# SyncE's loads of a graph network's second layer in another order, kept one-hots a block ahead

### Which function is being tuned?

```python
def _L1_gnn_ref(atom_features, bond_features, pair_indices, kernel, bias):
    bond_mats = (bond_features @ kernel + bias).reshape(E, d, d)
    neigh = atom_features[pair_indices[:, 1]]
    msgs = jnp.einsum('eij,ej->ei', bond_mats, neigh)
    return jax.ops.segment_sum(msgs, pair_indices[:, 0], num_segments=atom_features.shape[0])

edge_index = jnp.stack([src, dst])
edge_index_t = jnp.stack([src, dst], axis=1)
x = _layernorm(x + _L0_gnn_ref(x, edge_index, L0_gnn_W_tp, L0_gnn_weight, L0_gnn_bias), axis=-1)
x = _layernorm(x + _L1_gnn_ref(x, edge_attr_16, edge_index_t, L1_gnn_kernel, L1_gnn_bias), axis=-1)
```

### What was edited?

In each step of the second layer SyncE now issues nodes and edge parts for the block after next first, then the kept one-hots of the next block instead of the running one, each chunk when the scatter before it in its buffer has ended, with masks and table windows after the first chunk and the raw features after the second. The kept one-hots of block 0 and the masks of blocks 0 and 1 are issued before the wait for the table; a buffer of constants that shares memory with the one-hots moves to its end.

```diff
-        kb = hflat[:, 0:2 * (C + 1) * LO * C]...
+        kb = hflat[:, NK * CM * HI - 2 * (C + 1) * LO * C:]...
...
                 for i in range(2):
                     load_masks(i, r * NB + i, i)
+
+                sp.wait_ge(s_ytabh, (C // 2 + 1) * 16)
+                sp.wait_ge(s_ytabl, (C // 2 + 1) * 16)
+                for i in range(2):
                     load_table(i, i)
 
             def step1(b, n, u, i, j, left):
                 z = L[1]
-                if i == 0:
-                    load_edges(n + 2, 2, u)
-                    load_raw(j + 1 if left >= U else 0, u + 1)
-                if i == 2:
-                    load_edges(n + 2, 1, u + 1)
-                if left >= 2:
-                    load_masks(b + 2, n + 2, (i + 2) % U)
-                    load_table(b + 2, (i + 2) % U)
+                load_nodes(b + 2 if left >= 2 else 1 - left, n + 2, (i + 2) % U)
+                load_edges(n + 2, (i + 2) % U, u if i == 0 else u + 1)
                 for k in range(NK):
-                    load_kept(b, n, k)
-                if i == 1:
-                    load_edges(n + 2, 0, u + 1)
-                load_nodes(b + 2 if left >= 2 else 1 - left, n + 2, (i + 2) % U)
+                    load_kept(b + 1 if left >= 1 else 0, n + 1, k)
+                    if k == 0 and left >= 2:
+                        load_masks(b + 2, n + 2, (i + 2) % U)
+                        load_table(b + 2, (i + 2) % U)
+                    if k == 1 and i == 0:
+                        load_raw(j + 1 if left >= U else 0, u + 1)
...
+            for k in range(2):
+                load_kept(0, 0, k)
+
             sp.wait_ge(s_yz, 1)
             ...
+            sp.wait_ge(s_yp, C // 2 + 1)
+            for k in range(2, NK):
+                load_kept(0, 0, k)
             sp.wait_ge(s_ones, U * 16)
             sp.wait_ge(s_pats, 32)
-            sp.wait_ge(s_ytabh, (C // 2 + 1) * 16)
-            sp.wait_ge(s_ytabl, (C // 2 + 1) * 16)
             sp.wait_ge(s_ready1, 1)
             over_passes(sp, L[1], first1, step1, last1)
```

More of the change, by code:

```diff
@@ L218, in bass_gnn_resnorm_two_layers @@
         kp = sb("kp", [128, 2, C + 1, C], F16)
-        kb = hflat[:, 0:2 * (C + 1) * LO * C].rearrange("p (k q l i) -> p k q l i", k=2, q=C + 1, l=LO)
+        kb = hflat[:, NK * CM * HI - 2 * (C + 1) * LO * C:].rearrange("p (k q l i) -> p k q l i", k=2, q=C + 1, l=LO)
         xt = sb("xt", [128, 2, A, NP], F16)
@@ L611, in _ @@
                 sp.wait_ge(L[1].nodes_in[i], cnt * (NJ * 16) + 16)
+                sp.sem_inc(s_sp_waits, 1)
+            for k in range(NK):
+                sp.wait_ge(L[1].kept_in[k], cnt * (NB * 16) + 16)
                 sp.sem_inc(s_sp_waits, 1)
```

### What did one profiled run look like?

The page is one execution under the profiler, slowest core; times in us unless marked ns, Lnnn a source line. Parts: engine busy times, 40 slices in busy tenths (PEclk is TensorE's granted clock), DMA queues, the critical chain, the costliest instruction groups (busy, mean ns, idle before and its releaser), DMA issues.

```text
span 882.7 us, 21208 instructions
## 1 busy us (share of the span) xinstructions
PE 722.2 (82%) x5170; PEld 431.4 (49%) x5171; DVE 736.8 (83%) x1659; ACT 681.1 (77%) x1148; POOL 35.2 (4%) x57
## 2 busy tenths in 40 slices
PE   1549999999999999946178878989887978989792
PEld 1526555555555555526145545545444544545451
DVE  5589999999999999996087978778787978779796
ACT  2279999999999999825087878678777867868770
POOL 2140000000000000102000000000000000000002
PEclk9999999999999999988579999999989999999997
DMA  3256767667766767515436465554646565565653
GB/s 114 69 175 231 247 225 241 237 223 243 239 222 227 251 230 231 191 48 159 126 105 179 138 181 152 152 159 136 182 114 181 134 167 152 138 178 139 176 141 94
DMA packets 97835, 152.88 MB, mean 173 GB/s; under 512 B 21016, under 2 KB 86749, under 8 KB 97810
## 3 DMA queue, kind: packets, MB, share of 16 engines
q1 hardware_dynamic: 95970, 146.96, 55.1%
q0 software_dynamic: 1840, 5.63, 2.3%
HBM read 93.33 MB, written 48.64 MB: 161 GB/s over the span
## 4 chain that ended last, share of the span: by engine, by line
PE 27%; DMA 10%; SPq 9%; DVE 7%; issue 5%; ACT 1%; ACTq 0%; DVEq 0%
PE ps L1281 20%; DMA hoh<-one_hots_kept 8%; PE ps L1270 5%; SPq L513 2%; SPq L502 2%; PE ps L1342 1%; SPq L526 1%; SPq L524 1%; DVE vst L1132 1%; DVE yq L1136 1%; DMA message_parts<-reg 1%; DVE reg L1167 1%; DVE vst L1054 1%; DMA raw<-in_edge_dram 1%; SPq L520 1%
## 5 line engine op out<-in xcount | busy, mean ns | idle before, releaser
L1281 PE MATMUL ps<-hoh,vst 125*128 125x392 f16 x3300 | 590.5, 335 | 71.7 <-DMA hoh<-one_hots_kept 51.4
L1281 PEld LDWEIGHTS ps<-hoh,vst 125*128 125x128 f16 x3300 | 313.4, 99 | 318.9 <-DMA hoh<-one_hots_kept 59.4
L742 ACT ACTIVATE habs<-iota_hi,nodes 125x392 f32<-125x392 f16 x594 | 343.4, 632 | 14.8 <-DVE nodes L1036 13.6
L752 ACT ACTIVATE hoh<-habs 125x784 f16<-125x784 f32 (+1 forms) x330 | 262.9, 797 | 22.1 <-PE ps L1281 22.1
L1048 DVE TENSOR_SCALAR hoh<-iota_hi,nodes 125x392 f16<-125x392 f16 x726 | 196.0, 317 | 3.5 <-ACT gparts L729 3.5
L1054 DVE TENSOR_TENSOR vst<-gparts,nodes 125x1280 f16<-125x1280 f16 x165 | 135.3, 820 | 0.0
L1054 DVE TENSOR_TENSOR vst<-mpart,nodes 125x1280 f16<-125x1280 f16 x165 | 135.0, 818 | 0.0
L1167 DVE TENSOR_TENSOR reg<-ps,reg 125x960 f32<-125x960 f32 x66 | 65.3, 990 | 80.8 <-ACT reg L765 80.2
L1270 PE MATMUL ps<-ywin,est 59*128 x825 | 76.4, 223 | 25.2 <-issue 25.1
L765 ACT COPY reg<-ps 125x960 f32<-125x960 f32 x66 | 53.6, 812 | 40.6 <-PE ps L1270 40.0
L1270 PEld LDWEIGHTS ps<-ywin,est 59*128 59x128 f16 x825 | 57.8, 94 | 55.3 <-issue 47.2
(11 more groups left out here) (174 smaller groups left out, 281.9 us busy)
## 6 DMA issues: line engine op xcount, KB each, us to landing
one_hots_kept<-hoh SPq DMA_DIRECT2D x165, 196.0 KB, 3.9
hoh<-one_hots_kept SPq DMA_DIRECT2D x165, 196.0 KB, 5.4
reg<-dst_scratch SPq DMA_DIRECT2D x35, 781.2 KB, 4.2
est<-eparts SPq DMA_DIRECT2D x105, 97.7 KB, 3.3
nodes<-nodes_kept SPq DMA_DIRECT2D x35, 212.5 KB, 3.7
raw<-in_edge_dram SPq DMA_DIRECT2D x36, 195.3 KB, 4.0
nodes_kept<-nodes SPq DMA_DIRECT2D x33, 212.5 KB, 4.3
efr<-in_edge_dram SPq DMA_DIRECT2D x35, 195.3 KB
```

The costliest lines, as they stand in the source:

```text
L742: ins = nc.scalar.activation(habs[:, c, a, :], iota_hi[:], ACT.Abs, bias=hi8[:, i, t:t + 1], scale=-1.0)
L752: nc.scalar.activation(hoh[:, k, first:first + m, :], habs[:, c, 0:m, :], ACT.Relu, bias=1.0, scale=-1.0).then_inc(z.hoh_act, 1)
L1281: ins = nc.tensor.matmul(acc, vst[:, k, a, g, :], hoh[:, k, a, :], start=False, stop=False, skip_group_check=True)
```

### How fast was the old version?

| | before |
|---|---|
| time, median of 3 runs | 886.45 us (885.65 to 886.49) |
| profiled execution: its own time, span in the trace | 884.49 us, 882.7 us |
| busy: PE, DVE, ACT | 722.2, 736.8, 681.1 us |
| q1 (SyncE's DMA): MB, share of 16 engines | 146.96 MB, 55.1% |
| granted TensorE clock, mean | 0.952 |
| DVE spread of a chunk (L1054), mean | 818 to 820 ns |
| DVE one-hot (L1048), mean | 317 ns |

### What did the forecast say?

It took TensorE's third scatter waiting on late raw features every third block as the bound: eleven rounds at 46 against 37.6 us give +92, the start gives back 9, 886 + 83, near 968; predicted 966 us, range 938 to 990.

### Faster or slower?

Run time went up by 35.7%.

| | before | after |
|---|---|---|
| time, median of 4 runs each | 886.05 us (883.16 to 886.49) | 1201.57 us (1200.59 to 1203.76) |
| ratio | | 1.3574 (1.3538 to 1.3609) |
| span of the profiled execution | 882.7 us | 1202.0 us |
| granted TensorE clock, mean of the span | 0.952 | 0.82 |
| first scatter to last, from the timelines | 448.31 to 865.15 us | 446.97 to 1183.9 us |

Slower, as forecast, but by 315 us where 80 had been forecast. Up to the first scatter the two traces differ by 1.3 us, and behind the last one by little: all of it lies in the second layer's scatters, 417 us before and 737 us after.

What follows compares the result with a forecast made beforehand.

Steps and rivals of the forecast that it cites:

- the kept waits: Second layer, TensorE: its waits for kept one-hots, 51.4 us in all, are taken away by loads running a block ahead.
- the raw features: Every third block: loaded only after the block's second scatter, so the third scatter starts about 11.5 us after the second ended.
- the table: Second layer's messages: no wait for table windows was forecast; three blocks of work without waits were put at 33.5 us.
- the clock: TensorE in each round of three blocks: up to 2.7 us more where the clock falls in the raw stall.
- the start: Ahead of the first block: first kept loads land while the table is made, so scatters begin some 9 us earlier.
- The sum: Second layer: eleven rounds of 46 us against 37.6 give +92 us, the start gives back 9, near 968 us.
- The forecast's 835 us: Whole kernel: about 835 us if the split does not hold the third scatter and both gains stand; faster had chance 0.05.

### Why was the prediction right in direction and wrong in size?

**The main cause.** 886.05 us became 1201.57 because SyncE's step was moved one block later against TensorE for every load, and only the kept one-hots, the ones stored in the first layer and loaded again in the second, got a block of lead in return (a load's lead is the work between its issue and its first use). Raw features and table windows then came late: in the second layer TensorE waited 173.9 us behind the split of the raw features and 133.7 us for the table, and did the same matmuls in 430.1 us instead of 364.7, at a mean granted clock of 0.74 instead of 0.97. With masks, table, edge parts and raw features given their lead back (kept loads left a block ahead) the kernel took 890.62 us, and with the edge parts' copies of the second and third block of each round sent earlier still 861.15 us, 2.9% (2.3 to 3.4) under the kernel before. So the kept one-hots a block ahead were no mistake: in that fastest kernel TensorE waited 2.7 us for them, against 51.4 before. Over the layer neither SyncE's issues nor its queue were at their limit: in the changed kernel SyncE waited 436.8 of 737 us for TensorE, and the fastest kernel moved 164 GB/s there against 88. The Trainium skill, Perfetto Trace Analysis, section What "DMA-bound" means, counts an issuing engine's track solid with DMA slices as one way to be bound; the track here was not, by the 436.8 us.

**Right: the kept waits go.** 51.4 us of waits for kept one-hots had been forecast to disappear, and no such wait is left in the changed kernel.

**Right in mechanism, too small in size: the raw features.** The step said that the third scatter of every third block waits for the raw features and starts about 11.5 us after the second ended. In the round from 656 us of the trace it was 17.5 us (656.58 to 674.06), of which 16.8 were idle. Two terms were mis-sized. From the end of the second scatter to the first raw issue 0.7 us had been reckoned, as if SyncE stood ready; it was 4.9 us (to 661.43), because the six loads ahead of raw in the step take SyncE 6.7 us, and TensorE had run its two chunks meanwhile. From that issue to the raw features' landing it was 7.5 us (to 668.98), not 5.6. The rest, 5.1 us of splits, one-hot and spread, came as reckoned. That edge parts stand in the same wait was not seen: with raw alone a round earlier the stall was still up to 8.0 us and the time 1106.48 us.

**Missed: the table.** This is the step that failed: the prediction stated that SyncE's waits now follow the running block, and then followed one of the loads behind them, the raw features, not each. It put three blocks of work at 33.5 us with no wait but the raw stall, so the table stood in its sum at nothing. The table window had also lost its block of lead, and it lands some 5.8 us after its issue, with 2.1 us more until the messages start: in two blocks of three TensorE waited some 6 to 7 us, 133.7 us in all. With the table and the slot masks alone loaded a block earlier, the waits fell to 21.1 us and the time to 1061.92 us.

**Mis-sized: the clock.** Up to 2.7 us a round had been allowed for a fall of the clock, 30 us in all; TensorE's busy time grew by 65 us. A round had three long waits, not one, and in the round from 656 us of the trace the granted clock was 0.54, 0.51 and 0.50 in the stretch behind each.

**Wrong: the start.** 9 us had been forecast from the first block's loads issued early; the first scatter came 1.3 us earlier (446.97 against 448.31). The chain of waits showed the first kept load as a bar of 10 us, and the prediction took the bar for a gain. The messages ran beside it, from 436.46 us on, and only then the spread of the first chunk; TensorE's idle time ahead of the first scatter that the load had ended was 3.19 us, as the timeline of TensorE before shows:

```profile
436.46 2.08 PE L1270 MATMUL ps<-ywin,est 59*128 x15 [18.31 <-issue]
...
448.31 6.16 PE L1281 MATMUL ps<-hoh,vst 125*128 125x392 f16 x20 [3.19 <-DMA hoh<-one_hots_kept]
```

After, the messages start 1.1 us later, at 437.55, and the scatter follows the spread:

```profile
446.97 5.61 PE L1290 MATMUL ps<-hoh,vst 125*128 125x392 f16 x20 [0.79 <-DVE vst L1063]
```

**The sum.** A round of three blocks was forecast at 46 us and took 67.0 in the mean (737 / 11): 39.1 us of TensorE's work, 15.8 of waiting behind the raw split and 12.2 for the table. The forecast's 33.5 us of work was sound, as TensorE was busy for 33.2 us a round in the kernel before (364.7 / 11). Two slips were small: 886 + 83 is 969 and not 968, and the scatters before run to 865.15 us and not 862, which makes a round 37.9 us and not 37.6. The forecast's 835 us, for a change in which nothing comes late, was not reached either: in the fastest kernel a round took 35.9 us (395 / 11), of which 1.7 were waits. With all other loads at the head of each step, about as they were, and the kept loads still a block ahead, the kernel took 1103.82 us, so the order inside the step is the smaller part of the matter.

### What carries over to other kernels?

When one load in a program-ordered queue gets a longer lead by waiting on a later event, every load behind it in that stream waits for that event too: write down, for each load, which block's work releases it and which block needs it, before and after, and check that all of them keep a lead longer than their issue, landing and what reads them. A buffer's being free is the earliest time for a load, and here the buffers were free before the place that the new order gave the loads: in the fastest kernel, which sends raw features a round and the others a block earlier, SyncE waited in the second layer for the buffers of the kept one-hots alone. A bar in a chain of waits is not what its removal gives: here the bar was 10.0 us, the idle time just before the waiting instruction 3.2, and the gain 1.3.

### What did the runs show of the hardware?

A wait cost more than its length. The windows of the changed kernel across one stall, just behind it, and later in the same round (us, then busy time and number of instructions of PE, PEld, DVE, ACT and POOL, granted clock, DMA share, GB/s):

```profile
657.50:674.00 16.50, 0.00 (x0) 0.00 (x0) 3.13 (x4) 5.02 (x7) 0.00 (x0) 0.56 0.34 88
674.00:680.50 6.50, 6.44 (x21) 2.67 (x22) 6.36 (x14) 4.65 (x10) 0.00 (x0) 0.54 0.12 31
682.00:687.00 5.00, 5.00 (x30) 2.80 (x30) 4.35 (x9) 4.33 (x9) 0.00 (x0) 1.00 0.39 118
```

TensorE did nothing for 16.5 us, and the granted clock was 0.54 in the stretch behind it, close to the lower of its two levels (1.2 of 2.4 GHz): 20 scatter matmuls took 6.47 us, against 3.49 at the full one. The Trainium skill, TensorE: Matmul & The Clock Gate, Part 1, puts an idle array at 1.2 GHz and a busy one at 2.4. The trace agrees, with 0.56 in the idle stretch and 1.00 later in the round, and the 0.54 shows that the low clock still held for the first work behind the wait.

How soon a load lands did not decide the time. Kept one-hots landed a median 5.4 us after issue in the kernel before and 2.9 us in the changed one, with 151 and 88 GB/s in the second layer. The fastest kernel's took 5.1 us, at 164 GB/s, and TensorE waited for them 2.7 us in all, where it had waited 51.4. Traffic alone does not set the landing time either: with every load's lead given back and 151 GB/s it was 3.7 us.
